# Linear attention: feature products in two halves side by side, one bank for neighbour work

## Chip, cores and metric

The kernel runs on one core of a Trainium2 chip. The metric is the device time of one execution in microseconds (us); the median of several executions counts.

## What is computed

A small language model tower on 4096 tokens (16 sequences of 256, width 256): token embedding, softmax attention and a top-2 mixture of 8 experts (layer 0); then linear attention with 16 heads and a top-1 mixture of 8 experts with layer norm (layer 1). The change lies in the linear attention of layer 1, per head of 16 numbers:

```python
qkv = x @ w_qkv.T + b_qkv
zn = z / max(norm(z), 1e-12)                       # z: q or k of one head
proj = einsum('bhtd,rhdm->rbhtm', zn, omega)       # 2 nodes x 32 features
fused = (proj ** 2 / sqrt(32)) * exp(clip(proj * sqrt(2 s) - s, -20, 20)) * ...
kv_cum = cumsum(kf * v); k_cum = cumsum(kf)
out = (qf . kv_cum) / max(qf . k_cum, 1e-6)
y = out @ w_out.T + b_out
```

It is followed by layer norm, the router's logits and the choice of one expert per token. All is float32.

## The kernel before

The kernel writes out every engine's order of work by hand, with semaphores between the engines. TensorE (PE) multiplies, ScalarE (ACT) takes exponentials and copies, VectorE (DVE) does the rest of the elementwise work, GpSimd (POOL) gathers and scatters rows and adds long arrays, SyncE (SP) issues plain transfers.

The stage of linear attention works on **pairs** of sequences, eight of them (512 tokens, four tiles of 128). A pair has 16 **units**: two sequences times eight pairs of heads. A unit u is a pipeline over the engines, all in the function `middle`:

- `products` (L1389, PE): the features of q and k of two heads: `omega` (128 rows, of which the heads not wanted are zero) times `zT`, 512 columns (256 tokens of q, 256 of k), into bank 0. It waits until ACT has read the unit before. PE issues it four units ahead.
- `feature_parts` (L1755, L1757, ACT): exponential and weighted square of the product.
- `features` (L2048, L2053, DVE): clip, and product of the two. It stands three units ahead.
- `scores` (L1401, L1402, PE): two heads, each on 64 rows (half the height of PE), two units ahead; the score banks are double, so it waits for the mask of the unit two before.
- `copy_cross` (L1763, ACT) and `mask` (L2060, DVE): scores out of their banks, the diagonal blocks masked.
- `values` (L1424, L1428, PE): values and denominators, on 32-column strips into bank 6.

Between units stands **neighbour work** on the pairs before and after pair j, all through the banks 1 and 7 (the tuple `E`), in the steps below (u is the unit behind whose `values` PE does it):

- for pair j+1: q and k (`make_qk`, L1448, u 1 and 3), v (`make_v`, L1457, u 5), transposes of the normalized q and k (`turn_z`, L1472, u 10 and 12); DVE adds biases (`add_bias` L2105, `add_v_bias` L2111), sums squares (L2118) and takes inverse roots (`length`); POOL scales by them (`unit_vectors`, L1255, two operations); ACT copies the transposes to `zT` (L1803);
- for pair j-1: inverse denominators (`invert_dens`), their spread (`spread_dens`, L1481, u 6), division, projection (`project`, L1490, u 8), `add_output` (L2140), layer norm (`statistics` L2082, `norm_scale` with an inverse root in small steps, L112 to L120), ACT's `normed2`, transposes (`turn_x2`, u 13), router (`router`, L1504: the gate's weights stand in PE, 512 tokens stream; u 14), then a copy by ACT and four transposes back (`turn_logits`, L1511, u 15);
- for pair j-2: DVE's `choose` (L329 to L344: the expert of every token) in u 1, PE's `ranks` (L352, L353) in u 4, DVE's `place` (row of every token) in u 5, POOL's scatter of the rows (`send`);
- for pair j+2: ACT's weighing of the gathered expert rows, POOL's sums (`add_experts`, L1238 and L1242, two operations; `add_bout`, L1248, one), statistics, `normed`, transposes (`turn_x`, L383, u 15).

Pairs 0, 1, 6 and 7 are written out, with neighbour work left out where there is no such pair; pairs 2 to 5 are two rounds of a loop over two pairs. In pair 0 the preparation of pair 1 stands in units 5 to 13. Each engine's order is fixed in its own function `pair`; a waiting instruction holds back all behind it on its engine.

## Time and profile before

| | |
|---|---|
| three runs | 1519.16, 1512.95, 1514.41 us; median 1514.41 |
| the profiled execution | 1516.45 us; its span 1514.5 us |
| PE, DVE, ACT, POOL busy | 1405.1, 766.8, 645.6, 466.4 us |
| mean granted clock of PE | 0.981 |

### The profile page before, as it was taken

How to read it: one execution, taken by the hardware profiler on the slowest of the kernel's cores; microseconds unless marked ns; L12 is line 12 of the kernel's file. 1: busy time of each engine (PE TensorE's matmuls, PEld its weight loads, DVE VectorE, ACT ScalarE, POOL GpSimd, SP SyncE). 2: the span in 40 equal slices, each digit the busy share in tenths (PEclk: the TensorE clock that was granted, in tenths of full speed). 3: DMA queues.
4: the chain of work that ended last, by engine and by line, in shares of the span. 5: the costliest groups of instructions: out<-in, count | busy, mean ns of one | idle time of the engine just before them, and what ended most of it. 6: DMA issues, size and time to landing. Idle time of an engine off the chain costs nothing.

```text
span 1514.5 us, 25806 instructions
## 1 busy us (share of the span) xinstructions
PE 1405.1 (93%) x7898; PEld 953.4 (63%) x7899; DVE 766.8 (51%) x2481; ACT 645.6 (43%) x1286; POOL 466.4 (31%) x505
## 2 busy tenths in 40 slices
PE   7999998999999999999978999998999999799994
PEld 6788887666676676676635555554555555466663
DVE  5466676500000000010467788887879787555443
ACT  1343433312212211212365665646575656454553
POOL 5436623220000000003156242433433121116555
PEclk9999999999999999999999999999999999999997
DMA  6401101434323423423011310101012013215331
GB/s 227 110 15 50 34 29 34 156 110 137 123 87 119 141 87 110 150 87 101 15 57 32 122 44 29 43 29 44 29 43 71 1 43 112 78 58 170 93 88 39
DMA packets 74288, 119.04 MB, mean 79 GB/s; under 512 B 10114, under 2 KB 56945, under 8 KB 73042
## 3 DMA queue, kind: packets, MB, share of 16 engines
q1 hardware_dynamic: 58754, 81.14, 16.9%
q0 software_dynamic: 15440, 36.73, 7.3%
q8 instruction: 50, 0.82, 0.2%
q14 instruction: 44, 0.36, 0.1%
HBM read 81.91 MB, written 41.07 MB: 81 GB/s over the span
## 4 chain that ended last, share of the span: by engine, by line
PE 73%; DVE 11%; issue 7%; ACT 5%; POOL 2%; DMA 1%; DVEq 0%; POOLq 0%; ACTq 0%; SPq 0%
PE banks L1601 15%; PE banks L1590 14%; PE banks L1389 5%; PE banks L1678 4%; PE banks L516 4%; PE banks L1692 4%; PE banks L1448 4%; PE banks L1424 4%; PE banks L1401 3%; PE banks L533 2%; PE banks L574 2%; PE banks L584 2%; PE banks L542 2%; PE banks L1457 1%; PE banks L1490 1%
## 5 line engine op out<-in xcount | busy, mean ns | idle before, releaser
L1601 PE MATMUL banks<-lin_w_area,all_big 128*128 128x256 f32 x1024 | 225.7, 381 | 2.4 <-ACT all_big L1894 1.9
L1590 PE MATMUL banks<-lin_xT_area,lin_w_area 128*128 128x512 f32 x512 | 223.6, 593 | 2.4 <-ACT lin_xT_area L1903 1.4
L1894 ACT ACTIVATE all_big<-banks,all_b1T 128x512 f32<-128x512 f32 x128 | 87.8, 687 | 320.0 <-PE banks L1590 320.0
L1601 PEld LDWEIGHTS banks<-lin_w_area,all_big 128*128 128x128 f32 x1024 | 193.2, 190 | 32.6 <-issue 5.6
L1590 PEld LDWEIGHTS banks<-lin_xT_area,lin_w_area 128*128 128x128 f32 x512 | 96.8, 190 | 117.4 <-issue 92.7
L1755 ACT ACTIVATE lin_w_area<-banks,all_f_shift,all_f_scale 128x512 f32<-128x512 f32 x128 | 99.8, 779 | 142.8 <-PE banks L1389 141.4
L2300 DVE TENSOR_TENSOR lin_y_area<-banks,lin_b_area 128x256 f32<-128x256 f32 x64 | 27.2, 425 | 194.7 <-PE banks L1601 194.7
L1317 POOL DMA_DIRECT2D out_moe<-lin_y_area x16 | 12.3, 768 | 367.3 <-issue 367.3
L1401 PEld LDWEIGHTS banks<-lin_w_area 64*128 64x128 f32 x512 | 41.2, 187 | 130.5 <-issue 104.0
L1401 PE MATMUL banks<-lin_w_area 64*128 64x256 f32 x512 | 92.4, 432 | 32.3 <-DVE lin_x_area L2060 32.1
L2053 DVE TENSOR_TENSOR lin_w_area<-lin_w_area 128x512 f32<-128x512 f32 x128 | 113.3, 885 | 10.1 <-ACT lin_w_area L1757 6.4
L2296 DVE COPY lin_xT_area<-banks 128x512 f32<-128x512 f32 x15 | 10.4, 691 | 202.8 <-PE banks L1579 202.8
L2060 DVE TENSOR_TENSOR lin_x_area<-banks,all_causal 128x512 f32<-128x512 f32 x128 | 87.9, 687 | 47.1 <-ACT lin_x_area L1763 40.5
L1424 PE MATMUL banks<-lin_x_area,lin_vz 128*32 128x256 f32 (+1 forms) x1024 | 109.0, 334 | 0.2 <-ACT lin_d_part L1811 0.2
L1428 PE MATMUL banks<-lin_x_area,lin_xT_area 128*32 128x256 f32 (+1 forms) x1024 | 109.0, 334 | 0.0
L476 POOL DMA_INDIRECT rows_moe<-lin_late_area x64 | 66.1, 1033 | 119.4 <-DVE lin_late_area L376 101.0
L1757 ACT ACTIVATE lin_w_area<-banks,all_f_weight 128x512 f32<-128x512 f32 x128 | 87.3, 682 | 0.0
L2048 DVE TENSOR_SCALAR lin_w_area<-lin_w_area 128x512 f32<-128x512 f32 x128 | 70.9, 554 | 18.5 <-ACT lin_w_area L1755 18.2
L1389 PE MATMUL banks<-lin_late_area,all_omega 128*128 128x512 f32 x128 | 68.9, 620 | 9.0 <-ACT lin_w_area L1757 6.2
L1692 PE MATMUL banks<-lin_late_area,lin_w_area 128*128 x312 | 74.6, 390 | 2.2 <-ACT lin_w_area L1964 2.1
L1678 PE MATMUL banks<-all_big,lin_turned_area 128*128 x156 | 71.1, 606 | 2.3 <-ACT lin_turned_area L1953 2.3
L1230 POOL DMA_INDIRECT lin_late_area<-out_moe,lin_place_now x64 | 65.6, 1026 | 24.4 <-issue 17.1
(331 smaller groups left out, 2555.7 us busy)
## 6 DMA issues: line engine op xcount, KB each, us to landing
lin_w_area<-in_L_ffn_W_dram SPq DMA_DIRECT2D x32, 1024.0 KB, 7.9
rows_moe<-lin_w_area SPq DMA_DIRECT2D x8, 1024.0 KB, 12.6
lin_x_area<-rows_moe SPq DMA_DIRECT2D x16, 512.0 KB, 9.3
out_moe<-lin_y_area POOLq DMA_DIRECT2D x16, 512.0 KB, 9.0
lin_xn<-rows_moe SPq DMA_DIRECT2D x39, 128.0 KB, 2.1
all_big<-in_L_ffn_expert_w_dram SPq DMA_DIRECT2D x8, 512.0 KB, 7.6
lin_y_area<-all_h SPq DMA_DIRECT2D x8, 512.0 KB, 3.8
lin_late_area<-in_L_ffn_expert_w_dram SPq DMA_DIRECT2D x8, 512.0 KB, 6.2
```

Source lines behind the costliest of these rows:

```text
L1389: pe.matmul(F_BANK, c.omega[:, g, :], zT[parity(q, u)][:, p, g // HALF, :], start=True, stop=True).then_inc(s["f_made"], 1)
L1401: pe.matmul(out[:, 0:T], f[r, T:T + P], f[r, 0:T], start=True, stop=True)
L1424: pe.matmul(AV_BANK[at_row:at_row + QUAD, cols[0]:cols[1]], v[:, p, t, v_at:v_at + QUAD], at[:, hh, 2 * t:2 + t, :], start=begin, stop=end)
L1428: ins = pe.matmul(AV_BANK[at_row:at_row + QUAD, T + cols[0]:T + cols[1]], strip[:, ones_at:ones_at + QUAD], at[:, hh, 2 * t:2 + t, :], sta ...
L1590: ins = pe.matmul(H_BANKS[n % 2], W1[q][:, k, n * P:(n + 1) * P], mxT[q][:, k, :], start=k == 0, stop=k == DC - 1)
L1601: ins = pe.matmul(Y_BANKS[t % 2][:, 0:D], hT[q][:, k, t * P:(t + 1) * P], W2[q][:, k, :], start=k == 0, stop=k == HC - 1)
L1678: ins = pe.matmul(y_bank[q], x1T[q][:, k, :], c.W1[:, bass.ds(e[q] * DC + k, 1), :], start=k == 0, stop=k == DC - 1)
L1692: ins = pe.matmul(y_bank[q][:, 0:D], hidT[q][:, k, :], W2r[:, bass.ds(e[q] * HC1 + k, 1), :], start=k == 0, stop=k == HC1 - 1)
L1755: act.activation(ex[u % RING][:], F_BANK, ACT.Exp, scale=c.f_scale[:], bias=c.f_shift[:])\
L1894: act.activation(hT[q][:, n, :], H_BANKS[n % 2], ACT.Gelu, bias=c.b1T[:, bass.ds(e * HC + n, 1)])\
L2053: dve.tensor_tensor(feat[u % RING][:], ex[u % RING][:], pr2[u % RING][:], ALU.mult)\
L2060: dve.tensor_tensor(attn[u % AT_RING][:, :, 0:3:2, :], a_banks(u)[:, :, 0:3 * P].rearrange("p h (b t) -> p h b t", b=3)[:, :, 0:3:2, :], c ...
```

## The change

The columns of q and k in `w_qkv` are reordered on the host, so that a turned tile of 128 rows holds q and k of the same four heads: q in rows 0 to 63, k in rows 64 to 127; `omega` stands twice, once for each half. `products` becomes two matmuls of 64 rows by 256 columns, into banks 0 and 1. Neighbour work keeps one bank, 7 (pair 0's preparation and pair 7's end use 7 and 1); each step is cut in halves of one bank, a half waits for the half before it to be taken out, and halves stand behind the values of units 0 to 15: q/k in u 15 (of the pair before), 0, 1, 2; v in 3, 4; spread in 5, 6; projection in 7, 8; `turn_z` in 9, 10, 11 and, ahead of the values, 12; `turn_x2` in 12 and, ahead of the values, 13; `turn_x` in 13, 14. DVE (ACT for the turned tiles) takes a half out in the next unit, behind mask and features. The router has the tokens as weights and streams the gate's eight columns; its logits and the ranks go to a free corner of a score bank, ahead of the scores of units 15 and 2, so the copy and the transposes of the logits go. DVE's two inverse roots of a pair become one over eight columns (`norm_scales`, u 10); `choose` stands in u 0, `place` in u 4, inverse denominators in u 2, statistics in u 8 and 9. The steps that DVE counts in two pairs of the loop go from 158 to 134. The core of the diff:

```diff
-    F_BANK, A_BANKS, AV_BANK = c.bank[0], 2, c.bank[6]
+    F_BANKS, F_PARTS, A_BANKS, AV_BANK = (c.bank[0], c.bank[1]), c.ps[:, 0:2, 0:T], 2, c.bank[6]
...
-    E = (c.bank[1], c.bank[7])
...
+    BOTH, ONE = (c.bank[7], c.bank[1]), (c.bank[7], c.bank[7])
...
+    def corner(u, n):
+
+        return c.bank[A_BANKS + 2 * (u % 2)][:, 3 * P:3 * P + n]
...
-                pe.wait_ge(s["zT_ready"], (j + u // UNITS) * 4 + p * 2 + g // HALF + 1)
+                all_turned = DC * 2 if first(j) and u == 0 else p * 2 + g // HALF + 1
+                pe.wait_ge(s["zT_ready"], (j + u // UNITS) * 4 + all_turned)
...
-            pe.matmul(F_BANK, c.omega[:, g, :], zT[parity(q, u)][:, p, g // HALF, :],
-                      start=True, stop=True).then_inc(s["f_made"], 1)
-
...
+            at = g // 2 % 2 * T
+            for part in two:
+                r = slice(BLOCK * HD * part, BLOCK * HD * (part + 1))
+                ins = pe.matmul(F_BANKS[part][:, 0:T], c.omega[r, g, :],
+                                zT[parity(q, u)][r, p, g // HALF, at:at + T], start=True, stop=True)
+            ins.then_inc(s["f_made"], 1)
+
...
+        def make_qk(j, p, t):
+
+            bank = prepare_banks(j)[t]
+            if p == 0 and t == 0:
+                pe.wait_ge(s["xT_ready"], turn(j, 0 if first(j) else 1))
+            elif not first(j):
+                pe.wait_ge(s["qk_ready"], j * 4 + 2 * p + t)
...
+        def spread_dens(j, p):
+
+            bank = finish_banks(j)[p]
+            if p == 0:
+                pe.wait_ge(s["den_known"], j + 1)
+            elif not is_last(j):
+                pe.wait_ge(s["ctxT_ready"], turn(j, 0))
...
+        def project(j, q, p):
+
+            bank = finish_banks(j)[p]
+            pe.wait_ge(s["ctxT_ready"], turn(j, p if is_last(j) else 1))
+            if p and not is_last(j):
+                pe.wait_ge(s["o_half"], j + 1)
...
+        def router(j, out):
 
             pe.wait_ge(s["x2T_ready"], turn(j, 1))
-            for p in two:
+            for n in range(PT):
+                t = n % TT
                 for k in range(DC):
-                    ins = pe.matmul(E[0][0:EXP, p * T:(p + 1) * T], c.gateT[:, k, :], x2T[p][:, k, :],
...
+                    ins = pe.matmul(out[:, n * EXP:(n + 1) * EXP], x2T[n // TT][:, k, t * P:(t + 1) * P],
+                                    c.gateT[:, k, :], start=k == 0, stop=k == DC - 1)
```

On PE, ACT and DVE in `pair`:

```diff
+                if place and u == 2:
+                    def in_corner():
+                        ranks(j - 2, corner(u + 2, (PT + 1) * EXP))
+                if finish and prepare and u == 15:
+                    def in_corner():
+                        router(j - 1, corner(u + 2, PT * EXP))
                 if u + 2 < UNITS or prepare:
-                    scores(j, u + 2)
-                if finish and u + early == 15:
-                    turn_logits(j - 1)
+                    scores(j, u + 2, in_corner)
...
+                else:
+                    if second and u == 0:
+                        make_qk(2, 0, 0)
+                    if prepare and u == 12:
+                        turn_z(j + 1, 1, 1, finish)
+                    if finish and u == 13:
+                        turn_x2(j - 1, 1)
+                    if finish and not prepare and u == 14:
+                        router(j - 1, ONE[0])
...
+                if prepare and u in (0, 1, 2):
+                    make_qk(j + 1, (u + 1) // 2, (u + 1) % 2)
+                if prepare and u in (3, 4):
+                    make_v(j + 1, u - 3)
+                if finish and u == 5:
                     if prepare:
                         pe.wait_ge(s["v_ready"], turn(j + 1, 1))
...
-                    spread_dens(j - 1)
...
+                if finish and u in (5, 6):
+                    spread_dens(j - 1, u - 5)
+                if finish and u in (7, 8):
+                    project(j - 1, 1 - q, u - 7)
+                if prepare and u in (9, 10, 11):
+                    turn_z(j + 1, (u - 9) // 2, (u - 9) % 2, finish)
...
+                    turn_x2(j - 1, 0)
+                if after and u == 13:
+                    pe.wait_ge(s["x2T_ready"], turn(j - 1, 1))
+                    turn_x(j + 2, 0)
+                if after and u == 14:
+                    turn_x(j + 2, 1)
...
-                    turn_x(j + 2)
+                    make_qk(j + 2, 0, 0)
```

```diff
-            act.activation(ex[u % RING][:], F_BANK, ACT.Exp, scale=c.f_scale[:], bias=c.f_shift[:])\
+            act.activation(parts_of(ex[u % RING]), F_PARTS, ACT.Exp, scale=c.f_scale[:], bias=c.f_shift[:])\
                 .then_inc(s["ex_ready"], 1)
...
+                if prepare and not opening and u in (10, 11, 12):
+                    copy_z(j + 1, (u - 10) // 2, (u - 10) % 2, 1 - q)
+                if finish and u == 13:
+                    copy_x2(j - 1, 0)
+                if after and not opening and u in (14, 15):
+                    copy_x(j + 2, u - 14)
...
+                if after and u in (0, 3):
+                    weigh(j + 2, u // 3)
+                if place and u == 1:
                     gate_sums(j - 2)
...
+                if finish and u == 11:
                     normed2(j - 1)
...
+                if prepare and u == 12:
+                    copy_z(j + 1, 1, 1, 1 - q)
+                if finish and u == 13:
+                    copy_x2(j - 1, 1)
+                if after and u in (12, 13):
+                    normed(j + 2, u - 12)
```

```diff
+        def norm_scales(finishing, coming):
...
+            at = slice(FINISHING if finishing is not None else COMING, COMING + PT if coming is not None else COMING)
+            rsqrt(dve, step, norms.rstd[:, at], norms.var[:, at], norms.tmp[:, at])
+            for pair_of, part, known in ((finishing, FINISHING, "norm2_known"), (coming, COMING, "norm_known")):
+                if pair_of is not None:
+                    dve.scalar_tensor_tensor(shifts[:, part:part + PT], norms.mv[:, part:part + PT, 0], -1.0,
+                                             norms.rstd[:, part:part + PT], ALU.mult, ALU.mult).then_inc(s[known], 1)
...
+        def keep_ranks():
+            pair_positions(dve, step, w, c.base1, corner(4, (PT + 1) * EXP))
...
-                mask(j, u)
+                mask(j, u, keep_ranks if placing and u == 4 else None)
...
+                if prepare and u in (0, 1, 2, 3):
+                    add_bias(j + 1, u // 2, u % 2)
+                if prepare and u in (4, 5):
+                    add_v_bias(j + 1, 1 - q, u - 4)
+                if finish and u in (6, 7):
+                    divide(j - 1, 1 - q, u - 6)
+                if finish and u in (8, 9):
+                    add_output(j - 1, u - 8)
+                if placing and u == 0:
+                    choose(j - 2)
+                if finish and u == 2:
                     invert_dens(j - 1)
...
+                if placing and u == 4:
                     place(j - 2)
...
+                if prepare and u in (3, 5):
+                    sum_squares(j + 1, u // 5)
+                if prepare and u in (6, 7):
+                    length(j + 1, u - 6)
+                if after and u == 8:
                     summed(j + 2)
-                    statistics(j + 2, norm)
+                    statistics(j + 2, COMING)
                 if finish and u == 9:
-                    add_output(j - 1)
...
+                    statistics(j - 1, FINISHING)
+                if finish and u == 10:
+                    norm_scales(j - 1, j + 2 if after else None)
```

## Rows read from the trace of the kernel before

**Rows 1.** The page, whole run: span, busy time of each engine.

```profile
span 1514.5 us, 25806 instructions
...
PE 1405.1 (93%) x7898; PEld 953.4 (63%) x7899; DVE 766.8 (51%) x2481; ACT 645.6 (43%) x1286; POOL 466.4 (31%) x505
```

**Rows 2.** Windows, pairs 0, 2, 6: length; busy PE, PEld, DVE, ACT, POOL; clock.

```profile
768.73:838.98 70.25, 59.10 (x481) 33.34 (x482) 51.53 (x112) 43.50 (x88) 44.06 (x45) 0.98 0.15 43
906.99:977.43 70.44, 65.17 (x522) 38.57 (x521) 58.46 (x146) 43.71 (x93) 27.47 (x25) 1.00 0.13 39
1192.91:1259.88 66.97, 63.89 (x514) 37.46 (x512) 51.34 (x125) 38.47 (x80) 11.31 (x12) 1.00 0.20 70
```

**Rows 3.** PE in time, around pair 2: start, length, line, operation, operands, records.

```profile
906.06 1.09 PE L383 MATMUL banks<-all_ident,lin_xn 128*128 128x128 f32 x8
906.99 1.02 PE L1389 MATMUL banks<-lin_late_area,all_omega 128*128 128x512 f32 x2
...
916.33 1.02 PE L1389 MATMUL banks<-lin_late_area,all_omega 128*128 128x512 f32 x2
917.28 0.71 PE L1401 MATMUL banks<-lin_w_area 64*128 64x256 f32 x4
...
918.14 0.41 PE L1424 MATMUL banks<-lin_x_area,lin_vz 128*32 128x256 f32 x2
...
918.93 1.12 PE L1389 MATMUL banks<-lin_late_area,all_omega 128*128 128x512 f32 x2
...
921.63 3.70 PE L1448 MATMUL banks<-all_wqkvT,lin_turned_area 128*128 128x512 f32 x8
925.17 1.02 PE L1389 MATMUL banks<-lin_late_area,all_omega 128*128 128x512 f32 x2
...
928.54 0.41 PE L352 MATMUL banks<-lin_sums,all_causal 128*128 128x40 f32 x2 [0.70 <-DVE lin_late_area L2105]
928.78 0.39 PE L353 MATMUL banks<-lin_hot,all_before 128*128 128x32 f32 x2
```

**Rows 4.** View of waits, pairs 1 to 6: total us, times, longest.

```profile
PE banks L1401 <- DVE lin_x_area L2060: 18.3, 32, 1.6
```

**Rows 5.** Timeline of PE in pair 0, unit 6.

```profile
792.21 1.23 PE L1401 MATMUL banks<-lin_w_area 64*128 64x256 f32 x4 [4.88 <-DVE lin_x_area L2060]
```

**Rows 6.** Timeline of DVE in pair 2.

```profile
910.67 0.36 DVE L329 MAX8 lin_best<-lin_logits 128x8 f32<-128x8 f32 x4
...
913.27 0.69 DVE L2060 TENSOR_TENSOR lin_x_area<-banks,all_causal 128x512 f32<-128x512 f32 x1 [0.31 <-DVE lin_sums L344]
...
927.13 1.28 DVE L2105 TENSOR_TENSOR lin_late_area<-banks,all_bqkv 128x512 f32<-128x512 f32 x2
...
963.15 1.40 DVE L2082 BATCH_NORM_STATS2 lin_norm_stats<-all_h 128x6 f32 x4
...
965.33 0.69 DVE L2060 TENSOR_TENSOR lin_x_area<-banks,all_causal 128x512 f32<-128x512 f32 x1
965.93 0.42 DVE L2048 TENSOR_SCALAR lin_w_area<-lin_w_area 128x512 f32<-128x512 f32 x1
966.38 0.69 DVE L2053 TENSOR_TENSOR lin_w_area<-lin_w_area 128x512 f32<-128x512 f32 x1
967.00 0.16 DVE L112 TENSOR_SCALAR lin_norm_rstd<-lin_norm_var 128x4 int32<-128x4 int32 x1
...
969.25 0.69 DVE L2060 TENSOR_TENSOR lin_x_area<-banks,all_causal 128x512 f32<-128x512 f32 x1
```

**Rows 7.** Groups by line of DVE, pairs 2 to 4: busy us, mean ns.

```profile
L2053 DVE TENSOR_TENSOR lin_w_area<-lin_w_area 128x512 f32<-128x512 f32 x48 | 44.6, 930 | 3.4 <-ACT lin_w_area L1757 1.9
...
L2048 DVE TENSOR_SCALAR lin_w_area<-lin_w_area 128x512 f32<-128x512 f32 x48 | 28.3, 589 | 5.4 <-ACT lin_w_area L1755 5.4
```

**Rows 8.** The same of POOL.

```profile
L1255 POOL TENSOR_TENSOR lin_late_area<-lin_late_area,lin_rn 128x1024 f32<-128x1024 f32 x6 | 12.0, 2020 | 22.9 <-DVEq L2131 22.9
...
L1238 POOL TENSOR_TENSOR lin_late_area<-lin_late_area 128x1024 f32<-128x1024 f32 x3 | 7.1, 2362 | 40.5 <-ACT lin_late_area L1789 40.5
```

More of the change, by code:

```diff
@@ L1886, in scalar @@
+                if finish and not prepare and u == 14:
+                    logits(j - 1, ONE[0])
         for name in ("ex_ready", "pr2_ready", "rows_sent"):
@@ L1932, in scalar @@
                     weigh(0, k)
-        copy_x(0)
+        for p in two:
+            copy_x(0, p)
         squares(0, 0)
@@ L1996, in scalar @@
         gelus(1)
-        copy_x2(PAIRS - 1)
+        for p in two:
+            copy_x2(PAIRS - 1, p)
         copy_hidden(1)
```

579 lines of the change are left out of this document (297 added, 282 removed).

## Prediction

> **What bounds the kernel now.** I read the page first: the run is one span of 1514.5 us in which TensorE (PE) is busy for 93% and VectorE (DVE) for 51% [rows 1]. Those shares mix stages. The change touches only the linear-attention stage, eight pairs of sequences, so I cut that stage with the view by windows, one window for each pair, counted from PE's feature product of unit 4. A middle pair (pair 2) takes 70.44 us, PE is busy for 65.17 of them and DVE for 58.46, at a granted clock of 1.00, the upper of its two levels, 2.4 GHz [rows 2]. The other windows follow from their ends: pair 1 takes 906.99 - 838.98 = 68.0, pairs 3 to 5 together 1192.91 - 977.43 = 215.5, 71.8 each, a backward jump of the loop among them.
>
> Then PE in order of time [rows 3]. The reader is to see that a unit without neighbour work is a solid block: feature product at 916.33, scores at 917.28, values at 918.14, next product at 918.93. That is 0.95 + 0.86 + 0.79 = 2.60 us, 41.6 for the 16 units, and neighbour work fills the rest. In pairs 1 to 6 PE waits at the scores for DVE's masking for 18.3 us altogether, 3 us a pair and never over 1.6 at once [rows 4]. So PE's own work is the bound of a pair, and DVE has 12 us of slack in it. Idle that does reach 4.88 us occurs once, in pair 0, and the four score records behind it take 1.23 us instead of 0.71 [rows 5, 3]: the clock had gone down to 1.2 GHz.
>
> **The parts of the change.**
>
> *Feature product.* Now: two passes of 128 rows by 512 columns. After: four passes of 64 rows by 256 columns, two and two on different row halves and banks. The scores have this form today: four passes of 256 and four of 128 columns. A pass of 512 takes 3.54 / 8 = 0.443 (eight from 921.63 to 925.17) [rows 3]; one after the other the scores would need 4 x 0.221 + 4 x 0.111 = 1.33, and they take 0.86. So halves do run side by side: 0.66 of passes, 0.20 to enter the form. Product and scores stand together in one form after the change: 0.44 + 0.66 + 0.20 = 1.30 for 1.81 now, a unit of 2.09, 0.51 less. The entry that a fill of full height adds behind it is not in the rows: none to 0.3 us, I take the 0.20.
>
> *Neighbour work in one bank.* Each fill is cut in two: four q/k halves and two v halves, two spreads, two projections, eight turnings. By the pass price the q/k, v and projection halves cost 1.77, a spread 0.89, a turning 0.47 (906.06 to 906.99 is two) [rows 3]. The router, now of 16 short passes whose weights change each time, goes by the ranks matmul, two passes in 0.24 [rows 3]: 1.9. With the ranks this is 22.1 us, entered at 20 places for 4.0. PE's sum for a pair becomes 16 x 2.09 + 22.1 + 4.0 = 59.5, against 70.44: if PE stayed the bound, 11 us a pair.
>
> On PE a half now waits until the one before it is taken out, with the next unit's product and scores queued behind it. DVE does that 1.06 + 0.6 after the mask, PE gets to the half 0.66 + 0.79 + 0.2 after it, so while DVE isn't late this costs 0.1 a unit at most.
>
> *What is late next: DVE.* Nearly all its neighbour work stays and is spread over units 0 to 10; in units 11 to 15 it only masks and makes features. The two inverse roots of a pair merge, which removes one run of 2.25 us (967.00 to 969.25) [rows 6]. From 58.46 that leaves 56.2. Its base unit is 1.67 (965.33 to 967.00) [rows 6]. Five base units stand in units 11 to 15 (8.35), and unit 0's 1.67 runs ahead. The other 46.2 can't begin before the q/k half at the end of the last pair's unit 15, because unit 0 first takes that half out (two take 1.28, overlapping, so 0.6) and the choice of experts (2.6, 910.67 to 913.27) is queued behind it [rows 6]. And it must end before PE's scores in unit 11, which want that unit's mask, 0.61 more. To these 46.8 come 2.0 of gaps (some 90 short instructions at 0.02; twelve of 0.16 fill 2.25 us) and 1.1 of waiting in unit 2: there DVE, at 0.1 + 0.6 + 2.6 + 1.67 + 0.6 + 1.67 = 7.2, waits for the third q/k half, which PE ends at 2 x (2.09 + 1.77 + 0.2) = 8.1, and gets it 0.2 later. So PE's scores of unit 11 stand about 50 us behind the start.
>
> From there PE sets the end: unit 11 2.3, units 12 and 13 3.4 each with two turnings, unit 14 2.8, unit 15 with router and q/k half 6.2: 18.1 us. A middle pair takes 50 + 18.1 = 68.1 us, only 2.3 less than now. ScalarE, busy for 43.71 us of a pair [rows 2], has its normalizations and copies of units 11 to 13 beside PE's 9 us there; if that cover breaks I give it up to 2 us, in the range alone. POOL, SP and the DMAs keep their order of work; only their triggers move.
>
> Within DVE's 46.8 stand the waits for POOL. Unhindered, clip and product take 0.42 and 0.69 [rows 6]; their means in pairs 2 to 4 are 0.589 and 0.930 [rows 7], so 0.41 a unit or 6.5 us a pair is lost. It is lost next to POOL's long sums [rows 8]. Today that costs nothing, because PE is late anyway; afterwards it is on the path.
>
> *The sum.* Pairs 2 to 5: 4 x 2.3 = 9.2. Pair 6, without the statistics of a coming pair (963.15 to 965.33, 2.2 [rows 6]), two turnings (1.3) and a q/k half (2.0): 62.6 for 66.97 [rows 2], 4.4. Pair 1 has no choice of experts but a fifth q/k half: 67.5, 0.5 less. Pair 0 [rows 2] keeps its waits for the gathered rows and wins 0.5 in four units: 2. Pair 7 has 12 feature products, 6.1 on PE, and loses the turning back of the logits; 0 to 8, I take 5, since DVE's roots stand in its path. At the start the first product waits for four copies rather than one: 1 more. Together -20.1. The profiled execution took 1516.45 us (its span is 1514.5), which makes 1496.3; the median of the three runs shown, 1514.41, is 2.0 below that execution, so 1494.
>
> **Rivals.**
>
> *DVE's waits for POOL fall where they cost nothing* (0.20). For: DVE has pauses in units 11 to 15, and its chain without those waits is 43.5, with PE's 18.1 behind it 61.6, close to PE's own 59.5. Against: POOL's sums start when weights and lengths are ready, and that is between units 3 and 9, where DVE is always at work. Pairs 2 to 5 then win 4 x 8.8, pair 1 6, pair 6 9, pair 7 6, pair 0 2, less 1 at the start: 57, so 1457; by PE's sum alone 8 less, 1449.
>
> *POOL's long operations count in full* (0.12). Three sums of 2.37 and two of 2.02 a pair are 11.1 us [rows 8]; if DVE has an instruction waiting at each from its first moment, 4.6 more in each of pairs 1 to 5, 23 together: 1517, no change. That is the Trainium skill's rule (SBUF — State Buffer, Who interferes with whom): a VectorE instruction with two SBUF inputs and a GpSimd instruction that reads SBUF exclude each other for the whole instruction, and the one issued first goes on. The trace agrees for clip and product, with means of 0.589 and 0.930 for 0.42 and 0.69; no row shows a short instruction held up.
>
> *The clock falls* (0.09), and the kernel is slower. In my forecast PE idles some 9 us a pair, mainly at the scores of units 6 to 11, 1 to 2 us each. Now the longest such wait, 1.6, leaves the clock at 1.00, and 4.88 did not [rows 4, 5, 2]. If these drop PE to 1.2 GHz, the 16.9 us of work in units 6 to 10 become 33.8 against DVE's 22.4: 11.4 more in pairs 2 to 6, 57 together, 1551. It decides from 4 us a pair on.
>
> *The halves don't run side by side* (0.06). The product keeps 0.88; 0.44 more in the five last and the first two units of six pairs is 18: 1512. The scores of today speak against it.
>
> **The numbers.** My forecast has 0.53, with 1480 to 1508 by a loss to POOL between 4 and 9 us and the bounds of pair 7. What this kernel's measurement can tell from no change is about 0.5%, 7.6 us. Faster by more: forecast, the first rival and a little of the second, 0.75; same: the rest of that and the fourth, 0.16; slower: the clock, 0.09. The range leaves out the clock and the half of the first rival that lies below its middle: 1455 to 1517.
>
> **What would show it.** Feature product and scores in 1.3 us a unit with no full-height pass between; the scores' idle time ahead of DVE's mask up from 3 to about 9 us a pair, in units 6 to 11; DVE busy for 56 us of a pair of 68, without a pause between units 2 and 11; clip and product still at means of 0.59 and 0.93. The forecast is wrong if PE is busy for over 95% of a pair of 60 us, if product and scores take 1.7, or if the granted clock of a pair is under 0.95.

## The result, and the profile of the changed kernel

The changed kernel takes 1511.33 us (median of 17 runs) where the kernel before takes 1515.47 in as many: a ratio of 0.9965, with a 95% interval of 0.9954 to 0.9976. It is faster, by some 5 us going by the ratio, about a quarter of the 20 that were forecast. Its profiled execution took 1514.66 us, 1.8 less than that of before; it is one of the slower of its kernel (they took 1507.26 to 1517.92), so the trace shows some 3 us less of the gain than the ratio does.

The view by windows, cut as for [rows 2] at the feature product of unit 4, here of pairs 0, 2 and 6:

```profile
768.04:840.14 72.10, 56.33 (x512) 36.77 (x512) 54.38 (x112) 45.49 (x91) 44.57 (x45) 0.93 0.16 45
911.11:982.55 71.44, 63.94 (x557) 42.18 (x556) 57.38 (x135) 43.28 (x91) 27.38 (x25) 0.95 0.12 38
1197.41:1260.88 63.47, 58.65 (x546) 40.50 (x545) 51.29 (x125) 36.87 (x73) 10.55 (x11) 0.97 0.22 76
```

Pair 2 is 1 us longer than before, pair 6 is 3.5 shorter, and the granted clock, which stood at 1.00 in pair 2, now stands at 0.95. PE is idle for 7.5 us of pair 2, against 5.3 before.

PE in order of time in pair 3 (it begins at 982.55 and ends at 1054.31), a unit with a q/k half, then unit 8, then unit 15:

```profile
986.64 0.70 PE L1405 MATMUL banks<-lin_w_area,all_omega 64*128 64x256 f32 x4
987.18 0.70 PE L1420 MATMUL banks<-lin_w_area 64*128 64x256 f32 x4
...
988.03 0.41 PE L1443 MATMUL banks<-lin_x_area,lin_vz 128*32 128x256 f32 x2
...
988.82 1.99 PE L1471 MATMUL banks<-all_wqkvT,lin_turned_area 128*128 128x512 f32 x4
990.74 0.70 PE L1405 MATMUL banks<-lin_w_area,all_omega 64*128 64x256 f32 x4
...
1022.26 3.60 PE L1531 MATMUL banks<-all_woutT,lin_ctxT 128*128 128x256 f32 x8 [2.77 <-DVE all_h L2240]
...
1034.35 0.71 PE L1420 MATMUL banks<-lin_w_area 64*128 64x256 f32 x4 [1.16 <-DVE lin_x_area L2157]
...
1046.51 0.70 PE L1405 MATMUL banks<-lin_late_area,all_omega 64*128 64x256 f32 x4
1047.14 1.06 PE L1549 MATMUL banks<-all_gateT,lin_x_area 128*128 128x8 f32 x8
1048.06 1.04 PE L1549 MATMUL banks<-all_gateT,lin_b_area 128*128 128x8 f32 x8
1049.03 0.85 PE L1420 MATMUL banks<-lin_w_area 64*128 64x256 f32 x4
```

The product (L1405) now leaves after 0.54 us instead of 0.95 [rows 3], and the unit with its q/k half takes 4.10. In unit 8 PE stands 2.77 us until DVE has taken out the first half of the projection; the second half then takes 3.60 us, where the first took 2.00. In unit 15 the router's sixteen passes take 1.9 us, and behind them the scores take 0.85 instead of 0.70.

The granted clock of three stretches of that pair (the column behind the five engines): the projection half in unit 8, the router in unit 15, and scores and values behind it.

```profile
1022.26:1025.86 3.60, 3.60 (x10) 2.56 (x10) 3.35 (x12) 0.00 (x0) 2.19 (x3) 0.54 0.12 27
1047.14:1049.03 1.89, 1.89 (x19) 1.86 (x17) 0.44 (x1) 1.43 (x3) 0.00 (x0) 1.00 0.02 4
1049.03:1052.50 3.47, 3.47 (x26) 1.99 (x26) 1.72 (x3) 0.69 (x4) 0.00 (x0) 0.56 0.03 7
```

In each of pairs 1 to 5 the clock goes down to the lower level, 1.2 GHz, twice: in unit 8, behind the idle time at the projection (2.77 us here), and behind the router, without any idle time. In pair 6 it goes down in unit 8 alone; in the kernel before it does so once in pairs 1 to 6, at the jump of the loop.

DVE in order of time in the same pair, five instructions that run beside POOL's long ones:

```profile
1000.51 1.24 DVE L2267 TENSOR_SCALAR lin_tv<-lin_psum_p 128x4 f32<-128x4 f32 x1
...
1002.08 2.36 DVE L366 TENSOR_TENSOR lin_taken<-lin_hot,lin_pos 128x32 f32<-128x32 f32 x1
...
1016.94 0.69 DVE L2157 TENSOR_TENSOR lin_x_area<-banks,all_causal 128x512 f32<-128x512 f32 x1 [0.22 <-DVE lin_rn L120]
1017.55 1.63 DVE L2143 TENSOR_SCALAR lin_w_area<-lin_w_area 128x512 f32<-128x512 f32 x1
1019.21 2.30 DVE L2148 TENSOR_TENSOR lin_w_area<-lin_w_area 128x512 f32<-128x512 f32 x1
```

And POOL's long ones:

```profile
999.36 2.36 POOL L1250 TENSOR_TENSOR lin_late_area<-lin_late_area 128x1024 f32<-128x1024 f32 x1 [17.38 <-ACT lin_late_area L1861]
1002.02 2.36 POOL L1254 TENSOR_TENSOR all_h<-all_h,lin_late_area 128x1024 f32 x1 [0.30 <-POOL lin_late_area L1250]
...
1016.97 4.00 POOL L1267 TENSOR_TENSOR lin_late_area<-lin_late_area,lin_rn 128x1024 f32<-128x1024 f32 x2 [4.73 <-DVEq L2233]
```

A product of 128 by 32 elements takes 2.36 us because POOL's second sum runs; clip and product take 1.63 and 2.30 for 0.42 and 0.69. The mask at 1016.94, which reads PSUM, takes its usual 0.69 beside POOL. With 0.17 for L2267 and 0.18 for L366 undisturbed (the profile of the quartered kernel below has 0.18 for the second), DVE loses 1.07 + 2.18 + 1.21 + 1.61 = 6.1 us by these four.

### The profile page after: what moved, and what is told of

It is laid out like the page before. It is cut to its first block, busy times and chain, and to the rows that moved or that the text cites. A ratio compares the mean times of both kernels' runs of the same rounds, so it can differ in the third digit from the quotient of the medians.

```text
span 1512.7 us, 26312 instructions
## 1 busy us (share of the span) xinstructions
PE 1383.8 (91%) x8186; PEld 982.3 (65%) x8187; DVE 765.1 (51%) x2426; ACT 643.9 (43%) x1278; POOL 464.8 (31%) x505
## 4 chain that ended last, share of the span: by engine, by line
PE 68%; DVE 14%; issue 8%; ACT 6%; POOL 2%; DMA 2%; DVEq 1%; POOLq 0%; ACTq 0%; SPq 0%
PE banks L1662 15%; PE banks L1651 14%; PE banks L1742 4%; PE banks L520 4%; PE banks L1471 4%; PE banks L1756 4%; PE banks L1443 3%; PE banks L1405 2%; PE banks L1420 2%; PE banks L537 2%; DVE lin_w_area L2143 2%; PE banks L578 2%; PE banks L588 2%; PE banks L546 2%; DVE lin_norms_stats L2179 1%
## 5 line engine op out<-in xcount | busy, mean ns | idle before, releaser
L1662 PEld LDWEIGHTS banks<-lin_w_area,all_big 128*128 128x128 f32 x1024 | 193.7, 190 | 32.2 <-issue 5.6
L1824 ACT ACTIVATE lin_w_area<-banks,all_f_shift,all_f_scale 128x512 f32<-128x512 f32 x128 | 100.4, 784 | 134.5 <-PE banks L1405 133.7
L1443 PE MATMUL banks<-lin_x_area,lin_vz 128*32 128x256 f32 (+1 forms) x1024 | 113.1, 344 | 0.7 <-ACT lin_d_part L1882 0.7
L1447 PE MATMUL banks<-lin_x_area,lin_xT_area 128*32 128x256 f32 (+1 forms) x1024 | 113.1, 344 | 0.0
L2148 DVE TENSOR_TENSOR lin_w_area<-lin_w_area 128x512 f32<-128x512 f32 x128 | 105.2, 822 | 9.2 <-ACT lin_w_area L1826 5.4
L1420 PEld LDWEIGHTS banks<-lin_w_area 64*128 64x128 f32 x512 | 54.2, 188 | 59.6 <-issue 50.6
L1443 PEld LDWEIGHTS banks<-lin_x_area,lin_vz 128*32 128x32 f32 x1024 | 50.0, 112 | 44.0 <-issue 11.3
L1242 POOL DMA_INDIRECT lin_late_area<-out_moe,lin_place_now x64 | 66.1, 1032 | 24.4 <-issue 17.1
## 6 DMA issues: line engine op xcount, KB each, us to landing
rows_moe<-lin_w_area SPq DMA_DIRECT2D x8, 1024.0 KB, 12.2
```

The costliest lines, as they stand in the source:

```text
L1420: pe.matmul(out[:, 0:T], f[r, T:T + P], f[r, 0:T], start=True, stop=True)
L1443: pe.matmul(AV_BANK[at_row:at_row + QUAD, cols[0]:cols[1]], v[:, p, t, v_at:v_at + QUAD], at[:, hh, 2 * t:2 + t, :], start=begin, stop=end)
L1447: ins = pe.matmul(AV_BANK[at_row:at_row + QUAD, T + cols[0]:T + cols[1]], strip[:, ones_at:ones_at + QUAD], at[:, hh, 2 * t:2 + t, :], sta ...
L1662: ins = pe.matmul(Y_BANKS[t % 2][:, 0:D], hT[q][:, k, t * P:(t + 1) * P], W2[q][:, k, :], start=k == 0, stop=k == HC - 1)
L1824: act.activation(parts_of(ex[u % RING]), F_PARTS, ACT.Exp, scale=c.f_scale[:], bias=c.f_shift[:])\
L2148: dve.tensor_tensor(feat[u % RING][:], ex[u % RING][:], pr2[u % RING][:], ALU.mult)\
```

## The experiments

Each ratio is to the kernel before, run on the same chip. The pair times come from the traces, one execution of each kernel, counted as for [rows 2]; pair 7 ends at the ranks behind it. Where pair 0 begins, behind work that no edit touches, differs by 6 us between the kernels with a single product (767.4 to 773.7), so the pairs tell more than one run's time. The two columns behind "pairs 1 to 5" split these five pairs at the start of DVE's mask of unit 11, about where the prediction splits a pair into 50 and 18.1. In pair 3 of the changed kernel it is this one, 51.0 us behind the start of the pair:

```profile
1033.52 0.68 DVE L2157 TENSOR_TENSOR lin_x_area<-banks,all_causal 128x512 f32<-128x512 f32 x1
```

| kernel | ratio, 95% interval | pair 0 | pairs 1 to 5 | up to unit 11 | behind | pair 6 | pair 7 |
|---|---|---|---|---|---|---|---|
| before |  | 70.2 | 353.9 | 251.2 | 102.7 | 67.0 | 54.7 |
| changed | 0.9965, 0.9954 to 0.9976 | 72.1 | 357.3 | 253.8 | 103.5 | 63.5 | 52.3 |
| router in halves | 0.9953, 0.9937 to 0.9969 | 73.1 | 354.3 | 253.5 | 100.8 | 62.1 | 52.3 |
| unit 8 in another order | 0.9942, 0.9923 to 0.9962 | 71.5 | 352.7 | 244.8 | 107.8 | 61.4 | 50.8 |
| weighing early | 0.9906, 0.9890 to 0.9923 | 73.0 | 343.0 | 242.6 | 100.4 | 63.5 | 52.3 |
| all three edits | 0.9842, 0.9823 to 0.9861 | 72.8 | 334.7 | 233.8 | 100.8 | 60.9 | 52.6 |
| changed, product twice | 1.0121, 1.0103 to 1.0139 | 72.8 | 369.7 | 262.9 | 106.8 | 66.2 | 52.8 |
| changed, POOL in quarters | 0.9858, 0.9836 to 0.9880 | 72.1 | 343.8 | 235.4 | 108.4 | 59.5 | 52.3 |
| three edits, DVE steps ahead | 0.9844, 0.9823 to 0.9865 | 72.8 | 338.4 | 234.4 | 104.0 | 62.6 | 50.2 |
| changed, two roots | 1.0088, 1.0071 to 1.0106 | 72.4 | 370.5 | 265.1 | 105.5 | 63.5 | 52.3 |
| spread | 0.9811, 0.9788 to 0.9833 | 72.4 | 329.0 | 230.7 | 98.3 | 62.1 | 51.3 |
| four edits | 0.9822, 0.9798 to 0.9847 | 72.2 | 337.6 | 233.8 | 103.8 | 61.7 | 52.3 |
| before, POOL in quarters | 0.9922, 0.9898 to 0.9947 | 74.1 | 341.4 | 234.0 | 107.3 | 64.7 | 53.2 |
| spread, product twice | 0.9991, 0.9980 to 1.0001 | 74.5 | 349.3 | 242.8 | 106.5 | 64.9 | 55.3 |

Behind that mask a pair of the changed kernel and of its variants takes 19.1 to 19.4 us where the clock does not fall from unit 9 on, 20.5 to 20.9 where it falls once, and 22.0 to 22.3 where it falls twice (pair 3, with the jump of the loop, and the kernels with two roots or with the product made twice apart). So a fall costs some 1.5 us there, and in which pairs it comes differs from kernel to kernel.

**Router in halves.**

```diff
...
-                if finish and prepare and u == 15:
+                if finish and prepare and u in (14, 15):
                     def in_corner():
-                        router(j - 1, corner(u + 2, PT * EXP))
+                        router(j - 1, corner(u + 2, PT * EXP), range((u - 14) * TT, (u - 13) * TT))
...
```

> The changed kernel, with the router's 16 short passes cut in two: eight in unit 14, eight in unit 15. Theory A (VectorE's chain sets units 0 to 11, TensorE the rest; the router's narrow passes, 2.0 us in a row, bring the clock down for the scores, values and q/k half behind them): the granted clock stays at 1.00 through units 14 and 15, unit 15 goes from 7.7 us to about 5.2, unit 14 from 2.8 to 3.8, a middle pair from 71.5 to about 70.0, and six pairs win 9 us: about 1502. Theory B (the fall has another cause, or TensorE's queue has nothing to win there): the clock falls all the same, no change, 1511.

PE in order of time in unit 15 of pair 3, the second half of the router and the scores:

```profile
1048.99 1.06 PE L1549 MATMUL banks<-all_gateT,lin_b_area 128*128 128x8 f32 x8
1049.98 0.71 PE L1420 MATMUL banks<-lin_w_area 64*128 64x256 f32 x4
```

The granted clock, in unit 11 of that pair and in its units 14 and 15, by the view by windows:

```profile
1032.00:1034.00 2.00, 2.00 (x10) 1.34 (x10) 1.86 (x8) 0.84 (x3) 0.84 (x1) 0.50 0.55 123
1045.14:1051.63 6.49, 6.49 (x75) 4.91 (x73) 3.44 (x5) 4.15 (x8) 2.17 (x1) 1.00 0.01 3
```

Locally theory A holds: the clock stays at 1.00, the scores are back at 0.71, and pairs 2 and 4 take 70.1 for 71.4. But in pairs 3 and 5 the clock now goes down in units 10 and 11 (0.50 at 1032), behind PE's waits for DVE, and takes the gain back; pair 3 also pays 1.5 us at the jump of the loop, which the changed kernel hid. Pairs 1 to 6 together win 4.3 us of the 9 expected, pairs 1 to 5 nearly all of their share behind unit 11 (2.7 of 3.0); in the median nothing that this measurement can tell is left.

**Unit 8 in another order.** DVE's order: mask, sum of the first projection half, statistics of the coming pair, then clip and product.

```diff
+                if finish and u == 8:
+                    add_output(j - 1, 0)
+                if after and not opening and u == 8:
+                    summed(j + 2)
+                    statistics(j + 2, COMING)
                 if u + 3 < UNITS or prepare:
                     features(j, u + 3)
...
-                if finish and u in (8, 9):
-                    add_output(j - 1, u - 8)
+                if finish and u == 9:
+                    add_output(j - 1, 1)
...
-                if after and u == 8:
-                    summed(j + 2)
-                    statistics(j + 2, COMING)
...
```

> The changed kernel, with VectorE's unit 8 in another order: mask, sum of the first projection half, statistics of the coming pair, and only then clip and product. Theory A (VectorE's chain is the bound, and its clip and product of unit 8 stand 2.8 us behind POOL's two unit-vector products, which do not hold up the mask, the sum out of PSUM or the statistics): the wait at clip and product goes to about 0.8, TensorE's 2.8 us wait ahead of the second projection half and its low clock behind it go too, and pairs 1 to 5 win 2 to 2.5 us each, pair 6 about 0.5: about 1500. Theory B (TensorE's own queue sets the pair): no more than 0.5 us a pair, 1509. Theory C (POOL holds up whatever VectorE issues, the statistics too): the wait only changes its instruction, no change, 1511.

DVE beside POOL's two products in pair 3:

```profile
1019.91 1.40 DVE L2179 BATCH_NORM_STATS2 lin_norms_stats<-all_h 128x6 f32 x4
...
1021.88 0.71 DVE L2184 TENSOR_SCALAR lin_norms_var<-lin_norms_mv 128x4 f32<-128x4 f32 x1
1022.71 0.82 DVE L2143 TENSOR_SCALAR lin_w_area<-lin_w_area 128x512 f32<-128x512 f32 x1
1023.56 0.69 DVE L2148 TENSOR_TENSOR lin_w_area<-lin_w_area 128x512 f32<-128x512 f32 x1
```

Theory C falls: the statistics take 1.40 beside POOL as they do without, and what DVE loses goes from 2.8 to about 0.9 (0.71 for 0.17, 0.82 for 0.42). PE's wait ahead of the second projection half is gone as well. Yet pairs 1 to 5 win 4.6 us, not 10 to 12. Up to the mask of unit 11 they win 9.0, so the edit did its work on DVE's chain. Behind it they lose 4.3: PE's waits at the scores rise from 21.5 to 29.3 us in pairs 1 to 6, and in pairs 2, 3 and 5 the clock falls in units 10 and 11 rather than in unit 8, behind two of these waits (in pair 3 1.18 us at 1025.00 and 1.83 at 1030.02). The window there:

```profile
1031.00:1035.00 4.00, 4.00 (x31) 2.48 (x29) 3.59 (x17) 1.63 (x3) 3.08 (x4) 0.57 0.71 172
```

**Weighing early.**

```diff
-                if after and u in (0, 3):
-                    weigh(j + 2, u // 3)
-                if place and u == 1:
+                if after and u in (0, 1):
+                    weigh(j + 2, u)
+                if place and u == 3:
```

> The changed kernel, with the second half of ScalarE's weighing of the coming rows in unit 1 rather than unit 3 (the sums of the gates go from unit 1 to unit 3), so that POOL's two row sums run during units 2 and 3, where VectorE has pauses and a reciprocal, and not during the placing of tokens in unit 4. Theory A (VectorE's chain is the bound): of the 3.3 us by which two short instructions of the placing are stretched, about 2 us a pair are won in pairs 1 to 5: about 1502. Theory B (TensorE's own queue sets the pair): no change, 1511. Theory C (the sums hold up as much wherever they fall): no change either, but clip or product of unit 3 becomes 2 us longer.

Theory A holds. In the medians 0.59%, 9 us, is won against the changed kernel, as expected. The trace shows more, 14.3 us in pairs 1 to 5, but it is the fastest of this kernel's six executions (1501.44 us; the others took 1504.16 to 1506.56, at a mean granted clock of 0.963 to 0.966 for 0.970). Up to the mask of unit 11 the five pairs win 11.2 us. POOL's sums now run at 986.95 and 989.60. The two short instructions of the placing are back at 0.17 and 0.18 us, and the second sum runs beside a reciprocal that it does not hold up; but the first holds up the clip of the denominators, 1.57 us for 0.28, so that 1.3 of the 3.3 us won are lost again:

```profile
987.89 1.57 DVE L2167 TENSOR_SCALAR lin_rden<-lin_xT_area 128x256 f32<-128x256 f32 x1
989.49 1.75 DVE L2168 RECIPROCAL lin_rden<-lin_rden 128x256 f32<-128x256 f32 x1
```

Behind unit 11 it is the clock that wins: from the second half of the router to the next pair this kernel takes 4.53 us at the end of pair 2 and 6.20 at the end of pair 3, with the same instructions (view by windows, the clock behind POOL's column):

```profile
974.46:978.99 4.53, 4.53 (x38) 2.75 (x38) 1.15 (x3) 1.59 (x5) 0.72 (x1) 1.00 0.00 0
1041.96:1048.16 6.20, 6.17 (x38) 3.46 (x38) 1.72 (x3) 1.58 (x5) 0.72 (x1) 0.72 0.01 4
```

So the router brings the clock down in some pairs and not in others; in the changed kernel it did in pairs 1 to 5 and not in pair 6. What decides between them no run shows.

**All three edits.**

> All three edits together: router in halves, unit 8 in the other order, weighing early. Theory A: the gains add, for they lie at different places of one chain: 4 to 5 us less in each of pairs 1 to 5, about 1485. Theory B: as the router in halves alone, at best 1502.

Against the changed kernel the three alone win 0.12, 0.23 and 0.59%, 0.94 together; at once they win 1.23% (0.9842 for 0.9965), 19 us. Theory B falls. By the traces the gains add up to the mask of unit 11, as theory A has it: 0.3, 9.0 and 11.2 us alone, 20.5 in sum, and 20.0 at once. Behind it they don't (2.7, -4.3 and 3.1 alone, 2.7 at once), since there the falls of the clock decide. Pairs 4 and 5 take 66.0 and 65.5 us at a clock of 1.00.

**POOL in quarters** (the changed kernel; the two sums and the unit vectors alike):

```diff
-            pool.tensor_tensor(yrow[:, 0:PT, :], yrow[:, 0:PT, :], yrow[:, PT:2 * PT, :], ALU.add)\
-                .then_inc(s["rows_summed"], 1)
+            for n in range(PT):
+                ins = pool.tensor_tensor(yrow[:, n, :], yrow[:, n, :], yrow[:, PT + n, :], ALU.add)
+            ins.then_inc(s["rows_summed"], 1)
```

> The changed kernel, with POOL's two row sums and two unit-vector products of a pair cut in four instructions each (0.5 to 0.6 us a piece rather than 2.0 to 2.4). Theory A (VectorE's chain is the bound, and a VectorE instruction waits only until the POOL instruction under way has ended): a hit costs at most 0.6 rather than up to 2.3; the 6 us a pair become 2 to 4, 2 to 4 us in each of pairs 1 to 5: about 1497. Theory C (POOL goes on to its next piece before VectorE gets through): the same wait under four pieces, no change, 1511. Theory B (TensorE's queue sets the pair): no change, 1511.

POOL in order of time in pair 4:

```profile
1064.86 2.81 POOL L1251 TENSOR_TENSOR lin_late_area<-lin_late_area 128x256 f32<-128x256 f32 x4 [18.03 <-ACT lin_late_area L1867]
1067.97 3.42 POOL L1256 TENSOR_TENSOR all_h<-all_h,lin_late_area 128x256 f32 x4 [0.30 <-POOL lin_late_area L1251]
...
1080.69 5.38 POOL L1273 TENSOR_TENSOR lin_late_area<-lin_late_area,lin_rn 128x256 f32<-128x256 f32 x8 [2.43 <-DVEq L2239]
```

DVE's product of 128 by 32 elements, by the view by lines, pairs 1 to 5 (busy us, mean ns):

```profile
L366 DVE TENSOR_TENSOR lin_taken<-lin_hot,lin_pos 128x32 f32<-128x32 f32 x4 | 0.7, 178 | 0.0
```

Theory A holds: 1.07% against the changed kernel, 16 us. Up to the mask of unit 11 pairs 1 to 5 win 18.4 us, 3.7 each; behind it they give back 4.9, with the clock down more often. POOL's work gets longer, 2.36 to 2.81 and 3.42, 4.00 to 5.38. Part of that is the cutting itself: the four pieces of the first sum, hardly held up, start 0.68 to 0.69 us apart. The rest is waiting: in the second sum two pieces last 0.91 and 1.17 us, where the others last 0.73.

**The same in the kernel before.**

> The kernel of before, with POOL's row sums and unit-vector products in quarters, the edit that took about 16 us off the changed kernel. Theory A (before the change TensorE's queue is the bound of a pair and VectorE has 12 us of slack): nothing to win, 1515, within 0.3%. Theory C (what VectorE loses to POOL counted before the change as well): about 15 us less, 1500.

Theory A missed. The kernel before gets 0.78% faster, 12 us, nearly three quarters as much as the changed one and near theory C. Up to the mask of unit 11 its pairs 1 to 5 win 17.2 us, 3.4 each. The view of waits, pairs 1 to 6, as in [rows 4]:

```profile
PE banks L1407 <- DVE lin_x_area L2066: 11.5, 16, 1.3
```

The 18.3 us of [rows 4] were not just DVE's ordinary lateness: 7 of them, and 6.7 us of other waits of PE for DVE that are gone from this view, went with POOL's long instructions. With quarters in both kernels the change still wins 0.65% (0.9858 / 0.9922).

**Two roots rather than one** (the changed kernel, `norm_scales(j - 1, None)` and then `norm_scales(None, j + 2)`).

> The changed kernel, with the inverse roots of the two pairs made one after the other in unit 10, as two runs of four columns, rather than as one of eight. Theory A (VectorE's chain is the bound): the second run of 2.2 us counts in pairs 1 to 5, 11 us: about 1522. Theory B (TensorE's queue sets the pair): no change, 1511.

Theory A holds: the merge counts. Up to the mask of unit 11 pairs 1 to 5 lose 11.3 us, 2.3 each, which is the 2.2 of the second run. In all they lose 13.2, and the median 1.2%, 19 us, more than the 11 expected. PE's longest wait at the scores rises from 1.4 to 3.4 us, and the clock falls behind it (view by windows, unit 11 of pair 2):

```profile
965.00:967.00 2.00, 0.00 (x0) 0.00 (x0) 1.69 (x11) 2.00 (x4) 0.31 (x1) 1.00 0.36 102
967.00:969.00 2.00, 0.80 (x4) 0.78 (x6) 1.90 (x6) 1.18 (x3) 0.00 (x0) 0.69 0.00 0
```

**Product made twice** (the changed kernel).

> The changed kernel, with both halves of each feature product made twice (the second time over the first), so that a product takes 1.08 us on TensorE rather than 0.54, a little more than the undivided product of before (0.95). Theory A (units 4 to 11 of a pair wait for VectorE, the others are TensorE's): 0.54 counts in about 8 of 16 units, 4.3 us a pair and 26 in six pairs, some 4 more in pairs 0 and 7 each: about 1541. Theory B (TensorE's queue sets the pair throughout): each of the 128 counts, 69 us, 1580.

An empty unit goes from 2.24 to 2.67 us, so the doubling adds 0.43 to a unit, 55 us over 128. It costs 1.57%, 24 us. But not all of the other 31 us is hidden behind DVE. Behind the router the clock now falls in one of pairs 1 to 5, and in the changed kernel in all five. From the router to the next pair, at the end of pairs 1 and 2:

```profile
910.52:915.96 5.44, 5.44 (x46) 3.66 (x45) 1.32 (x3) 2.38 (x6) 0.72 (x1) 1.00 0.00 0
983.71:990.73 7.02, 7.02 (x46) 4.34 (x45) 1.29 (x3) 2.38 (x6) 0.72 (x1) 0.76 0.01 2
```

At 1.6 us a fall the four that are gone give back some 6 us (an estimate from these two windows). So 24 to 30 of the 55 us count, near theory A's 30 and far from theory B's 69, and about half of what the halved product saves on PE (0.41 a unit) was hidden behind DVE in the changed kernel.

**DVE's steps ahead of the halves** (on all three edits).

```diff
...
+                if placing and u == 0:
+                    choose(j - 2)
+                if finish and u == 2:
+                    invert_dens(j - 1)
+                if prepare and u == 3:
+                    sum_squares(j + 1, 0)
                 if prepare and u in (0, 1, 2, 3):
                     add_bias(j + 1, u // 2, u % 2)
...
```

> The kernel with all three edits, and three steps of VectorE put ahead of the q/k half on which it waits: the choice of experts in unit 0, the inverse denominators in unit 2, the sum of squares in unit 3. Theory A (VectorE's chain from the start of a pair to unit 11 is still the bound, with 2.5 us of waiting ahead of the first half and 1.3 ahead of the third): about 3 us less in pairs 2 to 5, 1 to 2 in pairs 1 and 6: 14 less than all three edits, about 1480. Theory B (with the three edits TensorE's queue is the bound): no change to all three, 1494.

Nothing: 0.9844 for 0.9842. DVE's mask of unit 8 in pair 4, which begins at 1044.24:

```profile
1076.25 0.69 DVE L2171 TENSOR_TENSOR lin_x_area<-banks,all_causal 128x512 f32<-128x512 f32 x1 [0.21 <-DVE lin_rn L120]
```

The same mask in the kernel with all three edits, where the pair begins at 1043.62:

```profile
1075.85 0.69 DVE L2171 TENSOR_TENSOR lin_x_area<-banks,all_causal 128x512 f32<-128x512 f32 x1 [0.21 <-DVE lin_rn L120]
```

It stands 32.0 and 32.2 us behind the start. The lead was there, and was lost again in unit 3. The mask of unit 3 stands 9.4 us behind the start, 12.1 with all three edits; right behind it the product meets POOL's second sum:

```profile
1054.82 2.35 POOL L1254 TENSOR_TENSOR all_h<-all_h,lin_late_area 128x1024 f32 x1 [0.30 <-POOL lin_late_area L1250]
1054.84 2.88 DVE L2162 TENSOR_TENSOR lin_w_area<-lin_w_area 128x512 f32<-128x512 f32 x1
```

It takes 2.88 us for 0.69, and 2.76 to 2.90 in every one of pairs 1 to 5. With all three edits the two sums lie beside the clip of the denominators (1.57 for 0.28) and the reciprocal, which isn't held up. So the mask of unit 4 stands at 15.9 for 16.4, and the run decides neither for theory A nor for theory B: moving DVE's steps also moved what POOL's sum holds up. Taken as a sign against one chain from the start of a pair, it led to a new form, A2, for the next two kernels: what counts is DVE's work against PE's within a few units.

**Spread, and four edits.** Spread moves the statistics of the coming pair (2.2 us) out of unit 8 into unit 2; four edits leaves them there. Both have the three edits and the quarters. They differ in more than that: so that the statistics can come early, spread weighs both halves of the coming rows in unit 0, and it has three steps of DVE ahead of the q/k halves, as in the kernel before this. The lines below are those of the statistics.

```diff
...
-                if after and u == 8:
+                if after and u == 2:
                     summed(j + 2)
                     statistics(j + 2, COMING)
```

> All three edits and POOL's work in quarters, and VectorE's work taken out of the crowded units: ScalarE weighs the coming rows in unit 0, so that their sums are ready earlier, and VectorE takes their statistics (2.2 us) in unit 2 rather than 8; the choice of experts, the inverse denominators (unit 1 rather than 2) and the sum of squares stand ahead of the q/k halves on which VectorE waits. Theory A2 (VectorE can be early by no more than the two units that the score banks allow, so what counts is its work against TensorE's within a few units: in units 8 to 11 some 16.5 us against TensorE's 12.4): 2.2 us less there shorten pairs 1 to 5 by about 2 to 3.5 us beside the same edits with the statistics in unit 8: about 1478. Theory A as first put (one chain from the start of a pair): the statistics only change their place in the chain, and no more than 1 us a pair is won.

> All three edits and POOL's work in quarters, the statistics in unit 8. VectorE still loses about 2 us a pair to POOL there, 1.3 in unit 2 and 0.8 in unit 8. Both forms of theory A: the half in unit 8 counts, that in unit 2 only by the first form; 0.5 to 2 us a pair: 1486 to 1491.

Pairs 1 to 5 take 329.0 against 337.6 us, 1.7 each: more than the first form allows (1), a little less than A2 expected (2 to 3.5). But up to the mask of unit 11 only 3.1 of these 8.6 us are won, 0.2 to 0.5 in each pair but pair 4 (1.6), which is what the first form has. The mask of unit 8 even stands 1.2 to 1.5 us later in spread in those four pairs: the statistics mainly changed their place. The other 5.5 us lie behind unit 11, where in four edits the clock falls in pairs 1, 2, 3 and 5 and in spread in none. From the mask of unit 11 to the end of pair 2, four edits and then spread:

```profile
956.62:977.14 20.52, 19.59 (x180) 13.39 (x181) 11.53 (x20) 16.13 (x35) 6.40 (x6) 0.92 0.11 30
958.69:977.95 19.26, 18.11 (x181) 12.44 (x181) 13.16 (x29) 16.80 (x38) 8.38 (x8) 1.00 0.24 65
```

So A2 is not shown: most of the difference between these two kernels is the clock's. In the medians, 1488.99 against 1492.30, the intervals overlap. Four edits came out at 1492.3 itself, outside the 1486 to 1491 of its expectation: in the kernel that already had the three edits the quarters won 0.2% at most, not told from nothing, and up to the mask of unit 11 they won nothing (233.8 us in both).

Spread has the lowest median here: 1.9% faster than before, 1.5% faster than the changed one.

**Spread, product twice.**

> The spread kernel (three edits, quarters, statistics in unit 2), with each feature product made twice, as in the changed kernel above, where the 0.43 us that this adds to a unit (2.67 for 2.24) counted for 24 us of 128 x 0.43 = 55. Theory A2 (with VectorE's work spread TensorE paces all but three or four units of a pair): about four fifths count, 44 us, 1533. Theory D (VectorE or ScalarE still paces most units, and the halved product is hidden as before): 24 us or less, 1513 at most.

A2 missed: 1.8%, 27 us, near theory D. The waits say why. PE's waits at the scores in the spread kernel, pairs 1 to 6 (total us, times, longest):

```profile
PE banks L1426 <- DVE lin_x_area L2179: 15.8, 11, 1.9
```

The same with the product made twice:

```profile
PE banks L1430 <- DVE lin_x_area L2183: 5.5, 7, 1.2
```

Doubled, PE hardly waits and pair 2 takes 68.3 us; less 16 x 0.43 that is 61.4, PE's own time without the doubling. Spread takes 65.3, so nearly 4 us of that pair still go to waits: 1.58 and 1.19 at the scores of units 10 and 11 and, since DVE has more to do there, three shorter ones in units 0 to 4.

## Why the prediction was wrong

The picture of a pair was largely right, DVE's chain up to unit 11 and then PE, but both of its terms were too small. By the profiled executions the gain was 1.8 us where the forecast had 20.1:

| part | forecast | measured |
|---|---|---|
| pairs 2 to 5 | 9.2 | -0.4 |
| pair 6 | 4.4 | 3.5 |
| pair 1 | 0.5 | -3.0 |
| pair 0 | 2 | -1.8 |
| pair 7 | 5 | 2.4 |
| ahead of pair 0 and behind pair 7 | -1 | 1.1 |

**The step that failed** is "A middle pair takes 50 + 18.1 = 68.1 us". Pair 3 takes 51.8 + 20.0 = 71.8 (982.55 to the scores of unit 11 at 1034.35, and from there to 1054.31). Of the 18 us that are missing, 13 lie in pairs 1 to 5 (it would be more, had the jump of the loop, some 4 us in pairs 3 and 4 of before, not been hidden). That the kernel is faster at all comes, by these traces, from pairs 6 and 7; pairs 1 to 5, from which half of the gain was to come, won nothing, so the right direction is in part luck.

- **DVE's part, 51.8 for 50.** Its busy time was right: 46.9 us for the 46.8 forecast, and in it 6.1 lost to POOL for 6.5. Too small was the idle time between its instructions, 4.9 us for 2.0 + 1.1: PE's q/k and v halves are waited for three times (0.90, 0.47, 0.20), not once, and some 3 us lie in small gaps between the many instructions.
- **PE's part, 20.0 for 18.1.** Units 11 to 14 took 12.2 for 11.9. Unit 15 took 7.8 for 6.2, since the router brings the clock down for scores, values and the q/k half behind it. The forecast priced the router as 1.9, which it is, and nothing behind it. Halving it keeps the clock at 1.00 there in every pair; and where the whole router leaves the clock up (weighing early, pairs 2 and 4) a pair takes 19.1 us behind the mask of unit 11, for 20.7.
- **The clock as a rival.** The forecast tied the fall to idle time of 1.6 to 4.88 us at the scores and to PE's work in units 6 to 10, at 11.4 us a pair. In pairs 1 to 6 the waits at the scores were 1.4 at most and left the clock alone; it fell behind 2.77 us at the projection, a wait that the forecast put at 0.1 "while DVE isn't late", and behind the router. Where it falls on PE's part it costs some 1.5 us a pair, not 11.4.
- **"Today that costs nothing, because PE is late anyway"** was wrong: with POOL's work in quarters the kernel before is 12 us faster, and its mask of unit 11 stands 3.4 us earlier in a pair. A mean slack of 12 us a pair does not absorb single holds of 2 us.
- **One chain from the start of a pair to unit 11** stands, as far as the runs go. The second run of roots adds 2.3 us a pair there for its 2.2, and what the three edits win there adds, 20.0 us for 20.5. The two runs that seemed to speak against it don't: of the steps moved ahead POOL's sum took the lead away again, and spread won mainly behind unit 11.
- **Right were** the side by side halves (0.54 us a product; a unit with a q/k half 4.10 for 4.06), so that rival falls, and POOL's share: neither free nor counted in full. PE's waits at the scores came to 3.6 us a pair for the 9 forecast, but 2.8 at the projection came on top. Pair 0 was forecast to keep its waits and win 2; it lost 1.8 instead, at a granted clock of 0.93 for 0.98, which no run took apart.

## What to carry to other kernels

Slack in the mean of a stage is no cover for single holds: where engines hand each other work with a short look-ahead, look for the wait that ends last. A helper engine's long instruction can hold another's short one for its whole length; cut it in pieces, or put it where the other engine reads PSUM or reduces. An edit that moves one engine's steps also moves what the helper holds up, so look for a new hold before taking "no change" as an answer. And price an edit on the matmul engine with the work behind it: what lowers its clock is paid there. Falls of the clock came in lumps of some 1.5 us here, in other pairs from kernel to kernel; split a stage at the point where they begin to count, or they pass for the effect of an edit.

## What the runs showed of the hardware

- A VectorE instruction of 128 by 32 elements with two SBUF inputs took 2.36 us for 0.18 beside a GpSimd sum, one of 128 by 4 with one input 1.24 for 0.17; the mask out of PSUM, the statistics and the reciprocal (1.75 us) kept their times. The Trainium skill (SBUF — State Buffer, Who interferes with whom) has a VectorE instruction with two SBUF inputs contend with a GpSimd instruction that reads SBUF, and one in a mode that uses both ports exclude GpSimd for the whole instruction; one with at most one SBUF input outside such modes doesn't contend. The traces agree for products, masks, statistics and reciprocals. The instructions with one SBUF input that were held (the one of 128 by 4, and the clips) would have to be in such a mode, which no trace shows. Short instructions were held as long as long ones.
- TensorE's granted clock fell from 2.4 to 1.2 GHz behind sixteen passes of eight columns, 1.9 us in which it was never idle, in pairs 1 to 5 of the changed kernel. Behind the same passes it stayed up in its pair 6, and in four of pairs 1 to 5 with the product made twice; behind eight of them at a time it stayed up in every pair.
